# Quantised x turned through the gate's banks at the start of a body, with both halves of the output projection behind it

**Trace summary.** One profiled execution on the slowest core, in us unless ns is written; L12 is line 12 of the kernel. 1 busy time (PEld: TensorE's weight loads), 2 busy tenths in 40 slices (PEclk: granted clock), 3 DMA queues, 4 the chain that ended last, 5 costly groups with the idle time before them and its releaser, 6 DMA issues. The chain is left out here.

```text
span 1848.9 us, 31210 instructions
## 1 busy us (share of the span) xinstructions
PE 1733.9 (94%) x10436; PEld 937.5 (51%) x10436; DVE 1485.2 (80%) x4723; ACT 958.7 (52%) x1300; POOL 622.9 (34%) x737
## 2 busy tenths in 40 slices
PE   6988999999999999999999999579999999999997
PEld 3555543434434444443434443346666666666665
DVE  7688678888888888888888883278888888888875
ACT  3544556666666666666666667323333343333331
POOL 7766621011020010200101001245655545555543
PEclk9999999999999999999999999699999999999998
DMA  5887645355464654636456431200010000010001
GB/s 173 237 233 208 190 92 92 68 88 93 63 100 69 103 85 71 101 66 101 83 77 94 71 72 31 72 12 12 24 40 28 23 23 23 23 45 23 11 12 35
DMA packets 141795, 141.77 MB, mean 77 GB/s; under 512 B 52704, under 2 KB 106080, under 8 KB 141664
## 3 DMA queue, kind: packets, MB, share of 16 engines
q1 hardware_dynamic: 141664, 140.12, 37.4%
HBM read 87.89 MB, written 42.99 MB: 71 GB/s over the span
## 5 line engine op out<-in xcount | busy, mean ns | idle before, releaser
L300 DVE CUSTOM_DVE_ANT_0 masked<-mx,future 128x512 bf16<-128x512 f32 (+3 forms) x1464 | 733.8, 552 | 123.5 <-PE mx L272 115.9
L1015 ACT ACTIVATE pt<-st 128x1024 f32<-128x1024 f32 (+2 forms) x640 | 581.3, 940 | 305.5 <-PE st L960 209.7
L272 PE MATMUL mx<-kp,qp 96*128 96x512 bf16 (+3 forms) x1464 | 381.6, 328 | 18.3 <-DVE mneg L300 12.5
L957 PE MATMUL st<-qp,kp 99*128 99x512 bf16 (+3 forms) x1536 | 394.3, 327 | 1.6 <-ACT pt L1015 0.5
L976 PE MATMUL oo<-pt,vg 128*32 128x512 f32 (+3 forms) x3072 | 314.0, 496 | 0.7 <-ACT pt L1015 0.7
L272 PEld LDWEIGHTS mx<-kp,qp 96*128 96x128 bf16 x1464 | 121.8, 97 | 314.9 <-DVE mneg L300 223.0
L960 PE MATMUL st<-identb,future 128*128 128x128 bf16 x1024 | 195.4, 220 | 0.0
L321 POOL CAST mparts<-mneg 128x32 bf16<-128x32 f32 x32 | 6.7, 209 | 555.3 <-DVE mneg L309 544.9
L1384 PE MATMUL psum<-wdT,hT 128*128 128x256 f32 (+1 forms) x768 | 190.3, 390 | 0.0
L957 PEld LDWEIGHTS st<-qp,kp 99*128 99x128 bf16 x1536 | 147.9, 98 | 81.2 <-ACT pt L1015 16.4
L1361 PE MATMUL psum<-wgT,xqT 128*128 128x352 f32 x512 | 164.1, 463 | 13.8 <-DVE h L1635 6.6
(11 more groups left out here) (122 smaller groups left out, 2079.3 us busy)
## 6 DMA issues: line engine op xcount, KB each, us to landing
qk_parts<-parts SPq DMA_DIRECT2D x128, 192.0 KB, 2.9
qp<-qk_parts SPq DMA_DIRECT2D x192, 128.0 KB, 5.4
kp<-qk_parts SPq DMA_DIRECT2D x192, 128.0 KB, 7.5
attn<-in_x SPq DMA_DIRECT2D x16, 512.0 KB, 5.4
v_gated<-vp SPq DMA_DIRECT2D x16, 512.0 KB, 3.8
vraw<-v_gated SPq DMA_DIRECT2D x32, 256.0 KB, 4.6
attn<-oT SPq DMA_DIRECT2D x256, 32.0 KB
rs<-inverse_sums SPq DMA_DIRECT2D x32, 256.0 KB
```

The source lines that it names most:

```text
L272: mm = pe.matmul(bank[:, at:at + w], env["qp"][g][0:ROWS, j, qt * P:(qt + 1) * P], env["kp"][g][0:ROWS, j, k0:k0 + w], start=True, stop=True)
L300: dve.tensor_tensor_reduce(out=env["masked"][:, bank_of(e), at:at + w], in0=bank[:, at:at + w], in1=mask, scale=-1.0, scalar=-MASKED, op0= ...
L957: mm = pe.matmul(at, kp[g][0:ROWS + MROWS, j, kt * P:(kt + 1) * P], qp[g][0:ROWS + MROWS, j, q0:q0 + w], start=True, stop=not diag)
L1015: act.activation(pt[:, s % RING, heads[0]:heads[-1] + 1, 0:w], unit(u), ACT.Exp, scale=EXP_SCALE).then_inc(exp_done, 1)
```

**Timings so far.**

| what | value |
|---|---|
| time, median of 3 runs | 1849.12 us (1848.21 to 1849.19) |
| the profiled execution's own time | 1850.69 us |
| its span | 1848.9 us |
| PE busy | 1733.9 us (94%) |
| DVE busy | 1485.2 us (80%) |
| ACT busy | 958.7 us (52%) |
| POOL busy | 622.9 us (34%) |
| one body of the last stage, 1554.30 to 1593.35 us | 39.05 us: PE busy 38.22, DVE 32.88, ACT 14.29, POOL 21.28, granted clock 1.00 |

**Computes.**

```python
def fp4_quant_dequant(x):
    xb = x.reshape(shape[:-1] + (shape[-1] // 16, 16))
    scale = jnp.maximum(jnp.max(jnp.abs(xb), axis=-1, keepdims=True) / 6.0, 1e-12)
    xn = xb / scale
    idx = jnp.searchsorted(_MID, jnp.abs(xn))
    return (_GRID[idx] * jnp.sign(xn) * scale).reshape(shape)
def fp4_linear(x, w):
    return jnp.einsum('bsk,nk->bsn', fp4_quant_dequant(x), fp4_quant_dequant(w))
def ffn(x, w_gate, w_up, w_down):            # H = 256, I = 704
    h = silu(fp4_linear(x, w_gate)) * fp4_linear(x, w_up)
    return fp4_linear(h, w_down)
# x is 8 x 1024 x 256; attention ends with (out @ w_out.T + b_out) * 0.1
x = layernorm(x + attention(x, ...))
x = layernorm(x + ffn(x, ...))
```

**Patch.** Quantised x is turned at the start of a body, ahead of both halves of the projection, and through the two GATE banks; ScalarE copies it from there. The turn therefore waits for the silu of the quad before it and no longer for the second sum. Gate waits for the silu that frees its banks; the waits for the product and for the first sum stand between gate and up. Down waits for the second sum of two tiles before, in all four tiles.

```diff
--- before.py
+++ after.py
@@ -1340,11 +1340,11 @@
                 def turn_xq(m):
                     pe.wait_ge(xq_ready, m + 1)
 
-                    wait(pe, x3_ready, TT * within(m, -1))
+                    wait(pe, silu_ready, TT * m)
                     wait(pe, xqT_ready, KH * m)
                     for f in range(KH):
                         for t in range(TT):
-                            mm = pe.transpose(psum[:, MIX + f, t * P:(t + 1) * P],
+                            mm = pe.transpose(psum[:, GATE + f, t * P:(t + 1) * P],
                                               xq[:, t * H + f * P:t * H + (f + 1) * P], ident[:])
                         mm.then_inc(xqT_ps, 1)
 
@@ -1352,10 +1352,12 @@
                     if t == 0:
                         pe.wait_ge(xqT_ready, KH * (m + 1))
 
-                        pe.wait_ge(x1_ready, 2 * within(m, 2))
-
-                    wait(pe, h_ready, TT * m + t)
+                    wait(pe, silu_ready, TT * m + t)
                     for bank, w in ((GATE, wgT), (UP, wuT)):
+                        if bank == UP:
+                            wait(pe, h_ready, TT * m + t)
+                            if t == 0:
+                                pe.wait_ge(x1_ready, 2 * within(m, 2))
                         for part in range(2):
                             for k in range(KH):
                                 mm = pe.matmul(psum[:, bank + part, 0:HALF], xqT[:, k, t * P:(t + 1) * P],
@@ -1374,11 +1376,7 @@
                 def down(m, t):
                     pe.wait_ge(hT_ready, TT * m + t + 1)
 
-                    if t < 2:
-                        pe.wait_ge(xqT_ready, KH * within(m, 2))
-                        wait(pe, x3_ready, TT * m)
-                    else:
-                        pe.wait_ge(x3_ready, TT * m + t - 1)
+                    wait(pe, x3_ready, TT * m + t - 1)
                     for k in range(IT):
                         rows = P if k < IT - 1 else IREST
                         mm = pe.matmul(psum[:, MIX + t % 2, 0:H], hT[0:rows, t % 2, k * P:(k + 1) * P], wdT[0:rows, k],
@@ -1386,11 +1384,10 @@
                     mm.then_inc(d_ps, 1)
 
                 def body(n, half, q):
-                    if has(n, 2):
-                        project_out(n + 2, 0)
                     if has(n, 1):
                         turn_xq(n + 1)
                     if has(n, 2):
+                        project_out(n + 2, 0)
                         project_out(n + 2, 1)
                     if isinstance(n, int) and n == -FIRST:
                         turn_weights(range(BEFORE_SUM, len(MOVES)))
@@ -1430,7 +1427,7 @@
                         act.wait_ge(xqT_ps, KH * m + f + 1)
 
                         wait(act, gu_ps, TT * m)
-                        act.activation(xqT[:, f], psum[:, MIX + f], ACT.Copy).then_inc(xqT_ready, 1)
+                        act.activation(xqT[:, f], psum[:, GATE + f], ACT.Copy).then_inc(xqT_ready, 1)
 
                 def take_hT(m, t):
                     act.wait_ge(hT_ps, TT * m + t + 1)
```

**Outcome.** Run time stayed within half a per cent, down by 0.16%.

The changed kernel takes 1846.96 us (median of 18 runs) against 1849.95 us before (18 runs): ratio 0.9984, 95% interval 0.9977 to 0.9991, so 1.7 to 4.3 us faster.

A forecast was written before the change was run, and what follows sets the result against it. The prediction took TensorE to bound the last stage, with time lost at the seams between bodies. Thirteen seams (-3.3 us), the last seam (-1.2) and the stage's start (-0.5) gave together -5.0 us: 1844.1 us, between 1840.5 and 1848.5.

The forecast's parts named there:

- the seam between bodies: Last stage, between bodies: TensorE's time is lost in three short waits; the change removes the second and third.
- the idle time of TensorE before the turn: Steady seam: PE, free from about 1587.5, idles about a microsecond for quantised x, which leaves GpSimd at 1588.40.
- A steady seam: Seam between steady bodies: terms give -0.30 us, taken as -0.25 us.
- the start of the turn: Steady seam: transposes of quantised x start at about 1588.45 instead of 1589.82, -1.37 us.
- the projection half that moved behind the turn: Steady seam: the first projection half, formerly ahead of the transposes, now follows them, +1.73 us.
- the idle time before gate: Steady seam: gate's wait for the first sum goes, -0.43 us.
- gate and up took 4.74 us: Steady seam: gate and up run without refilling the pipe, 4.74 us instead of 4.97, -0.23 us.
- an end of the transposes that would show: Steady seam: an end of a transpose group, formerly hidden in the wait, shows; gain taken as -0.25 instead of -0.30 us.
- All thirteen seams: Last stage: thirteen steady seams at -0.25 us each give -3.3 us.
- The last seam: Last seam, no projection between: transposes waited until 1785.03 though x was quantised at 1783.68; about -1.2 us.
- The start of the stage: Stage start: projection halves move behind a long wait, but gate starts ahead of the product; -0.5 us on balance.
- The feared loss: Every body: quantised x's product ends or is seen 0.5 us later; seams lose 0.25 us, time about 1851.

**Why the prediction was right on the whole, and too large.**

**The cause of the outcome.** The change gains and loses in the same seam. Gate no longer waits for the first sum and the product; that alone, put into the kernel before, shortened a body from 39.05 to 38.32 us and the kernel to 1840.61 us. But the new order places both projection halves behind quantised x, which GpSimd finishes about a microsecond after TensorE has run out of other work. TensorE waits there 1.20 us in every body, and the body ends at 38.89 us. With nothing but the first projection half moved back in front of the turn, that wait was gone, the body took 37.91 us and the kernel 1835.23 us; with the product that makes quantised x cut by 0.87 us the body became shorter by 0.88 us. So of the 1.14 us a body that the split of the waits and the new banks hold (0.73 us for the split, 0.41 us for the banks), 0.98 us is lost to the order.

**Where the kernel is bound.** The prediction took the seam between bodies for the place where it is decided, and the idle time of TensorE before the turn as its new price. This was right: after the change every wait of TensorE between 1357 and 1750 us, some ten bodies, is for quantised x. The Trainium skill (Perfetto Trace Analysis, Optimization Strategy) says to find the gaps of the busiest engine, to look which semaphore and whose instruction ends them, and to make that come sooner; the trace agrees, since the one gap left, of 1.20 us, names the product to shorten or to cover, and either removed most of it: covering it with the first projection half left a wait of 0.20 us for something else, and shortening the product left 0.33 us.

**A steady seam.** It was forecast to gain 0.25 us; it gained 0.16 us (39.05 to 38.89). The term that was mis-sized is the start of the turn, put 1.37 us earlier by assuming that TensorE starts 0.05 us after the product on GpSimd ends. In the bodies of the loop it starts about 0.23 us after:

```profile
1393.60 1.94 POOL xq L1518
1395.55 0.24 issue
1395.79 1.06 PE psum L1347 x8
```

In the unrolled bodies at the end of the stage the step is as forecast:

```profile
1743.63 1.94 POOL xq L1518
1745.57 0.04 issue
1745.62 1.09 PE psum L1347 x8
```

With 0.23 for 0.05 us the sum of the forecast's terms, -0.30, becomes -0.12 us, near the measured one. The other terms held: the projection half that moved behind the turn cost 1.73 us (both halves take 3.46 us), the idle time before gate went, and gate and up took 4.74 us where they had taken 4.97 us behind a wait. The forecast had taken 0.05 us off for an end of the transposes that would show; in the trace the projection follows them without a gap, and the loss is at the start of the turn.

**The second body of the steady part** (gate of quad 2 to gate of quad 3). The prediction counted it as any other; it gained 0.93 us. Before, the second tile's gate in it waited 0.54 us for the product:

```profile
1289.68 2.63 PE L1361 MATMUL psum<-wgT,xqT 128*128 128x352 f32 x8 [0.54 <-DVE h L1635]
```

The product, which VectorE takes up behind its norm factors in every body, started 8.18 us after the first gate matmul there and 7.00 us after it in a steady body. Of the difference 0.95 us is one VectorE instruction that scales h (L1585), which took 1.84 us instead of 0.89 us while GpSimd was working on the attention output; that the one slowed the other was not tried. After the change gate stands behind silu and runs on without a gap, and up finds the product there:

```profile
1292.42 2.53 PE L1363 MATMUL psum<-wgT,xqT 128*128 128x352 f32 x8
```

All thirteen seams together gave -2.98 us (-0.12, -0.93 and -1.93) where -3.3 us was forecast, so the sum was nearly right by luck: a steady seam that gained too little and one body that gained more than was counted offset each other.

**The last seam.** Forecast -1.2 us, read -1.35 us: there the transposes had waited for the second sum alone, and now start when x is quantised.

**The start of the stage.** This is the step that failed. The stretch up to the gate of quad 1 was put at -0.5 us on balance, from no row, and came to +0.69 us (43.84 to 44.53 us). Before, the first projection half of quads 1 and 2 ran while TensorE was waiting anyway; after, both halves run behind the late quantised x, and after an idle time. The sixteen matmuls of the projection then take 4.78 us, where they take 3.62 us in a steady body of the changed kernel:

```profile
1238.16 1.97 PE L1347 MATMUL psum<-ident,xq 128*128 128x128 f32 x8 [6.28 <-POOL xq L1518]
1239.92 4.78 PE L1324 MATMUL psum<-woT,aT 128*128 128x256 f32 x16
```

The busy times of the stretches tell why (stretch and length; busy us and instructions of PE, its weight loads, DVE, ACT and POOL; granted clock; DMA share; GB/s), here behind that wait, just after, and in a steady body of the changed kernel:

```profile
1238.16:1242.00 3.84, 3.84 (x13) 3.42 (x14) 3.56 (x5) 1.98 (x3) 2.06 (x2) 0.50 0.00 0
1242.00:1244.70 2.70, 2.70 (x14) 2.31 (x13) 0.69 (x1) 0.00 (x0) 2.70 (x3) 0.95 0.00 0
1396.00:1434.00 38.00, 37.46 (x160) 26.68 (x158) 32.13 (x68) 14.48 (x20) 20.86 (x18) 1.00 0.09 28
```

Behind a wait of 6.28 us the granted clock is 0.50, the lower level of 1.2 GHz; with waits of 1.2 us it stays at 1.00, the full 2.4 GHz. Before, the low clock was there too (0.55 from 1234.57 to 1238.10 us), but it fell on the first projection half alone, which had begun 0.79 us before quantised x was ready. So the gate of quad 1 came 6.16 us after the end of quantised x before, and 7.09 us after it now. The two parts can be told apart by the same stretch in other kernels, from one profile each: it took 42.66 us with the split of the waits alone, 1.2 us less than before, and 41.61 us in the changed kernel with the first half moved back ahead of the turn, 2.9 us less than in the changed kernel. The gain that was expected from the split is there, and the order costs more than it.

**The sum.** Forecast -5.0 us; the times say -3.0 us (1.7 to 4.3), and the two profiles, from the first quantised x on, -3.9 us (-2.35 us if the first projection, which ran 1.53 us longer after, is laid to the change, which stays open). The direction and the range held; the size was forecast too large by 2 us. The feared loss, a product that ends or is seen half a microsecond later and takes the gain away, came to a third. The product does not end later: TensorE was free of its last down matmuls at 1587.44 us and the product done at 1588.40 us in a seam before, at 1589.03 and 1589.99 us in one after, 0.96 us apart in both. The last down matmuls before:

```profile
1584.49 2.95 PE L1384 MATMUL psum<-wdT,hT 128*128 128x256 f32 x12
```

and after:

```profile
1586.08 2.95 PE L1382 MATMUL psum<-wdT,hT 128*128 128x256 f32 x12
```

It is seen some 0.18 us later than was assumed, and that is the part which came true.

**What to carry to other kernels.**

When a wait is taken away, look what the engine will stand in front of next: with its order changed as well, work that used to fill the time until late data can end up behind it. Try the parts of a change alone, since here the split of the waits of gate and up was worth 10 us, the whole change 3 us, and the change with eight matmuls moved back 15 us. Price a new release from rows of the same loop, and cold stretches at the start of a stage from their own rows.

**What the runs showed of the hardware.**

From the end of the product on GpSimd to the first transpose it took 0.22 to 0.24 us in all twelve bodies of the loop of the changed kernel, and 0.04 us in three of its four unrolled bodies (0.14 us in the first of the stage), with the same two instructions. In the loop the waits compare with a register's value, in the unrolled bodies with constants; that this makes the difference was not tried.

In the changed kernel the projection follows the transposes of quantised x, and gate follows the turn of h, without any gap, their waits having been met already. In the kernel before, each wait that was met late in a steady seam left 0.17 to 0.53 us of idle time, and the sixteen gate and up matmuls behind such a wait took 4.97 us instead of 4.74 us.
